# Scores in a ring of three single PSUM banks, every other task in a fourth, and layer norms applied on GpSimd

**Profile.** One profiled execution on the slowest core, in us unless ns is written; L12 is line 12 of the kernel. 1 busy time (PEld: TensorE's weight loads), 2 busy tenths in 40 slices (PEclk: granted clock), 3 DMA queues, 4 the chain that ended last, 5 costly groups with the idle time before them and its releaser, 6 DMA issues.

```text
span 2190.1 us, 38261 instructions
## 1 busy us (share of the span) xinstructions
PE 1811.3 (83%) x12692; PEld 1185.8 (54%) x12692; DVE 1319.0 (60%) x3650; ACT 1211.9 (55%) x2866; POOL 238.9 (11%) x416
## 2 busy tenths in 40 slices
PE   3678888888898888888888898888878888898887
PEld 2445645556565565645556565555645556564555
DVE  2566666566665756666565665756666566665543
ACT  1456556555655556556555555656556565655643
POOL 1010101101010110101001010110101101010100
PEclk8678978989998898988988899888988988998988
DMA  3000000000000000000000000000000000000000
GB/s 96 10 10 6 6 16 1 16 6 12 11 6 12 6 16 6 7 16 1 16 6 12 10 6 12 6 16 6 6 16 1 16 6 12 1 6 6 1 6 5
DMA packets 36632, 23.64 MB, mean 11 GB/s; under 512 B 10976, under 2 KB 35712, under 8 KB 36096
## 3 DMA queue, kind: packets, MB, share of 16 engines
q1 hardware_dynamic: 36352, 20.24, 3.3%
HBM read 16.04 MB, written 4.19 MB: 9 GB/s over the span
## 4 chain that ended last, share of the span: by engine, by line
issue 66%; PE 14%; DVE 7%; POOL 7%; ACT 4%; SPq 0%; POOLq 0%; DMA 0%; DVEq 0%; ACTq 0%
PE psS L959 9%; DVE nm L830 2%; POOL XB L450 2%; POOL rstd L444 2%; PE psT L959 1%; PE psO L959 1%; PE psT L1134 1%; ACT pt L558 1%; POOL rstd L434 1%; POOL ve L441 1%; ACT pr L573 1%; PE psX L959 1%; POOL CTk L474 1%; ACT L620 1%; DVE wc L950 1%
## 5 line engine op out<-in xcount | busy, mean ns | idle before, releaser
L558 ACT ACTIVATE pt<-psT 128x1024 f32<-128x1024 f32 (+1 forms) x256 | 263.2, 1028 | 350.8 <-PE psT L1134 350.6
L830 DVE TENSOR_REDUCE nm<-psS 128x8 f32<-128x1024 f32 (+1 forms) x256 | 303.4, 1185 | 204.2 <-PE psS L959 204.0
L1134 PEld LDWEIGHTS psT<-ident,pr 128*120 128x120 f32 (+1 forms) x2048 | 283.0, 167 | 234.5 <-issue 210.4
L1134 PE MATMUL psT<-ident,pr 128*120 128x128 f32 (+1 forms) x2048 | 351.3, 327 | 53.7 <-ACT pr L576 44.9
L573 ACT ACTIVATE pr<-psS,nm 128x120 f32<-128x120 f32 (+1 forms) x1024 | 289.4, 372 | 117.2 <-DVE nm L830 67.1
L959 PE MATMUL psS<-km,qg 32*128 32x480 f32 (+1 forms) x1024 | 319.1, 707 | 1.8 <-DVE X L808 1.4
L959 PEld LDWEIGHTS psS<-mo_w,hid 128*128 128x128 f32 x2048 | 247.3, 192 | 65.0 <-issue 61.4
L883 DVE SCALAR_TENSOR_TENSOR X<-psS,wgt,X 128x128 f32<-128x128 f32 x512 | 143.9, 343 | 215.9 <-PE psS L959 215.9
L620 ACT ACTIVATE hid<-psS,mo_b 128x512 f32<-128x512 f32 x256 | 179.2, 700 | 170.3 <-PE psS L959 170.2
L959 PE MATMUL psS<-XD,mo_w 128*128 128x512 f32 x512 | 270.3, 633 | 0.3 <-DVE lg L724 0.3
L959 PE MATMUL psS<-mo_w,hid 128*128 128x128 f32 x2048 | 250.0, 275 | 9.2 <-ACT hid L620 9.2
(11 more groups left out here) (152 smaller groups left out, 2164.3 us busy)
## 6 DMA issues: line engine op xcount, KB each, us to landing
X<-in_x SPq DMA_DIRECT2D x16, 256.0 KB, 3.9
out_x<-X SPq DMA_DIRECT2D x16, 256.0 KB, 3.5
ctx_in<-in_ctx SPq DMA_DIRECT2D x16, 240.0 KB, 3.2
msk_in<-in_mask SPq DMA_DIRECT2D x16, 240.0 KB, 2.7
mo_w<-in_mo_w SPq DMA_DIRECT2D x2, 1024.0 KB
ff_w<-in_ff_w SPq DMA_DIRECT2D x1, 768.0 KB
xa_w<-in_xa_w SPq DMA_DIRECT2D x1, 256.0 KB
xb_w<-in_xb_w SPq DMA_DIRECT2D x1, 256.0 KB
```

Of the source, the lines that this page charges most:

```text
L558: nc.scalar.activation(pt[i % 2][0:nk], psT[0:nk].rearrange("p a (h t) -> p (a h) t", t=P), ACT.Copy).then_inc(pt_s, 1)
L830: nc.vector.tensor_reduce(m.rearrange("p (a h) -> p a h", a=2), src, AX_X, ALU.max, negate=True).then_inc(nm_s, 1)
L1134: last = nc.tensor.transpose(psT[0:nk, h // 4, (h % 4) * P:(h % 4 + 1) * P], pr[i % 2][:, h, 0:nk], ident[:])
```

**Timings so far.**

- median of 3 runs: 2186.69 us (2179.6 to 2187.13)
- the profiled execution's own time: 2191.92 us
- its span: 2190.1 us
- granted TensorE clock, mean of the span: 0.881
- PE busy: 1811.3 us (83%), 12692 matmuls
- DVE busy: 1319.0 us (60%)
- ACT busy: 1211.9 us (55%)
- POOL busy: 238.9 us (11%)

**Reference program.**

```python
x = x + cross_attention(layernorm(x), ctx)              # one head over 128 channels, 120 keys
x = x + mixed_attention(layernorm(x))                   # 16 heads of 8 channels, 128 keys; its q, k, v
                                                        # weights are mixed per batch from 4 experts
                                                        # (gate on the mean over tokens, top 2)
x = x + cross_attention_16(layernorm(x), ctx, mask)     # 16 heads, 120 keys, masked scores
x = x + moe(layernorm(x))                               # 8 experts, hidden 256, exact gelu, top 2 per token

def layernorm(x, eps=1e-05):
    m = mean(x, -1); v = var(x, -1)
    return (x - m) / sqrt(v + eps)
```

**Patch.**

- Each unit's scores are two halves of one bank each, in a ring of three banks: half `h` of unit `i` is in bank `(2i + h) % 3`. The first half waits for the probabilities of unit `i - 2`, the second for VectorE's subtraction of unit `i - 1`. VectorE takes the maximum of each half by itself and subtracts in the first before it looks at the second; ScalarE takes the exponentials of the first half first.
- A fourth bank, `psA`, takes all other tasks, now 14 smaller steps, each beside a unit and not in a slot of its own: 16 slots in place of 24. Each task waits for the reader of the task before it.
- The scores of a turn's first unit are issued at the end of the turn before, and ScalarE does an exponential of one column there.
- In all four layer norms GpSimd applies mean and inverse deviation, four `tensor_scalar` of 128x128 per group and norm; VectorE did so before. GpSimd has one small `tensor_tensor` ahead of them.
- In the expert steps `h_bank` and `y_bank` use four single banks. Ranks and weights of the two gates are taken in other slots.

```diff
 
-ORDER = ((1, 0), (1, 1), "ctx", (1, 2), "keys", (1, 3), (1, 4), "scores", (1, 5), "turn", (1, 6), "values",
-         (1, 7), (0, 0), (0, 1), "x", (0, 2), (0, 3), (0, 4), (0, 5), "hidden", (0, 6), "route", (0, 7))
-SLOTS = len(ORDER)
-SLOT = {what: k for k, what in enumerate(ORDER)}
+SLOTS = 2 * UNITS
+BANKS = 3
+TASKS = {"ctx": 1, "x": 2, "keys": 3, "vals": 4, "queries": 5, "scores": 6, "exps": 7, "turn": 8, "sum": 9,
+         "x1": 11, "gate": 12, "weigh": 13, "x3": 14, "route": 15}
 
 
 def unit(k, groups):
 
-    if 0 <= k < SLOTS and isinstance(ORDER[k], tuple) and groups[ORDER[k][0]] is not None:
-        return ORDER[k]
+    if 0 <= k < SLOTS:
+        w, n = 1 - k // UNITS, k % UNITS
+        if groups[w] is not None:
+            return w, n
     return None
+
+
...
     for w in range(2):
         for b in range(GROUP):
-            if groups[w] is not None and SLOT[(w, 2 * b + 1)] + 4 + later == k:
+            if groups[w] is not None and number(w, 2 * b + 1) + 4 + later == k:
...
 
-        psS = [ctx.enter_context(nc.psum_tensor(f"psS{i}", [P, 2, 512], F32)) for i in range(2)]
+        psS = [ctx.enter_context(nc.psum_tensor(f"psS{i}", [P, 512], F32)) for i in range(BANKS)]
...
-        def at_slot(what, half):
-            return psS[SLOT[what] % 2][:, half, :]
+        def score_bank(w, n, h):
+
+            return psS[(2 * number(w, n) + h) % BANKS]
+
+        h_bank = (psS[2], psS[0])
+        y_bank = (psS[1], psA)
 
         consts = sem("consts")
...
             gp.sem_inc(lb_v, GROUP)
             gp.sem_inc(lb_r, GROUP)
+            gp.sem_inc(lb_n, GROUP)
             gp.wait_ge(consts, ALL_CONSTS)
             gp.wait_ge(fold_s, 2)
+
+            def normalise(g, layer):
+
+                gp.wait_ge(ln_r, at(g, "ln_r", layer + 1))
+                nc.gpsimd.tensor_tensor(waited[:], epst[:, 0:1], epst[:, 0:1], ALU.add)
+                for b in range(GROUP):
+                    nc.gpsimd.tensor_scalar(xn[layer][:, b, :], X[layer][:, b, :], mv[layer][:, b, 0:1],
+                                            rstd[layer][:, b:b + 1], ALU.subtract, ALU.mult).then_inc(ln_n, 1)
+
+            def normalise_batch(t, w, b):
+                i = batch(w, b)
+                k = 2 + w
+                gp.wait_ge(lb_r, at(t, "lb_r", i + 1))
+                nc.gpsimd.tensor_tensor(waited[:], epst[:, 0:1], epst[:, 0:1], ALU.add)
+                nc.gpsimd.tensor_scalar(xn[k][:, b, :], X[k][:, b, :], mv[k][:, b, 0:1],
+                                        rstd[k][:, b:b + 1], ALU.subtract, ALU.mult).then_inc(lb_n, 1)
 
...
                         add_bias(0, xb0_s)
                     end = ending(k, 2, groups)
                     if end is not None:
                         rstd_batch(t, *end)
-                    if a is not None and k == SLOT["values"] + 1:
+                        normalise_batch(t, *end)
+                    if a is not None and k == TASKS["sum"] + 1:
                         rstd_of(a, 1)
+                        normalise(a, 1)
                     if j == 2 and a is not None:
 
                         if c is not None:
...
-                    if k == SLOTS - 1:
-                        if d_ is not None:
-                            top_exp(d_, 1)
-                        if a is not None:
-                            top_exp(a, 0)
+                        nc.scalar.activation(XD[:], four(psA), ACT.Copy).then_inc(xds, 1)
+                    if a is not None and k == TASKS["weigh"] + 2:
+                        top_exp(a, 0)
+                    if d_ is not None and k == TASKS["route"] + 1:
+                        top_exp(d_, 1)
                     if d_ is not None and 0 <= j < HN:
                         gelu(t, d_, j)
                     front(a, c, d_, j)
+
+                if c is not None or d_ is not None:
+
+                    nc.scalar.activation(table[:], epst[:, 0:1], ACT.Exp)
 
             def copy_transposed(t, w, n):
...
                 i = number(w, n)
                 nk = (TOK, KEYS)[w]
-                S = psS[SLOT[(w, n)] % 2]
+                act.wait_ge(pt_p, at(t, "pt_p", i - 1))
+                act.wait_ge(sd_s, at(t, "sd_s", i + 1))
+                nc.scalar.activation(pr[i % 2][:, 0:4, 0:nk], sd[i % 2][:, :, 0:nk], ACT.Exp)
                 if w == 0:
-                    act.wait_ge(nm_s, at(t, "nm_s", i + 1))
+                    act.wait_ge(nm_s, at(t, "nm_s", 2 * i + 2))
                 else:
-                    act.wait_ge(nf_s, at(d_, "nf_s", n + 1))
-                act.wait_ge(pt_p, at(t, "pt_p", i - 1))
+                    act.wait_ge(nf_s, at(d_, "nf_s", 2 * n + 2))
                 for r in range(4):
                     h = n % 2 * HALF + 4 + r
-                    nc.scalar.activation(pr[i % 2][:, 4 + r, 0:nk], S[:, 1, r * nk:(r + 1) * nk],
-                                         ACT.Exp, bias=nm[w][:, n // 2, h:h + 1])
-                act.wait_ge(sd_s, at(t, "sd_s", i + 1))
-                nc.scalar.activation(pr[i % 2][:, 0:4, 0:nk], sd[i % 2][:, :, 0:nk], ACT.Exp).then_inc(pr_s, 1)
+                    last = nc.scalar.activation(pr[i % 2][:, 4 + r, 0:nk],
+                                                score_bank(w, n, 1)[:, r * nk:(r + 1) * nk],
+                                                ACT.Exp, bias=nm[w][:, n // 2, h:h + 1])
+                last.then_inc(pr_s, 1)
                 if w == 1 and n % 2 == 1:
                     b = n // 2
                     act.wait_ge(ew_v, at(d_, "ew_v", b + 1))
...
                     act.wait_ge(ctp, at(a, "ctp", 1))
 
                     if not (isinstance(a, int) and a == 0):
                         act.wait_ge(ctk_s, at(a - 1, "ctk_s", 1))
-                    nc.scalar.activation(CT[:, :, 0:KEYS], four(at_slot("ctx", 0))[:, :, 0:KEYS],
-                                         ACT.Copy).then_inc(cts, 1)
+                    nc.scalar.activation(CT[:, :, 0:KEYS], four(psA)[:, :, 0:KEYS], ACT.Copy).then_inc(cts, 1)
+                if k == TASKS["x"]:
                     act.wait_ge(xap, at(a, "xap", 1))
-                    nc.scalar.activation(XA[:], four(at_slot("ctx", 1)), ACT.Copy).then_inc(xas, 1)
-                if k == SLOT["keys"]:
+                    nc.scalar.activation(XA[:], four(psA), ACT.Copy).then_inc(xas, 1)
+                if k == TASKS["keys"]:
                     act.wait_ge(ka_p, at(a, "ka_p", 1))
...
-                    if k == SLOT["route"]:
-                        if d_ is not None:
-                            top2_ranks(d_, 1)
-                        if a is not None:
-                            top2_ranks(a, 0)
+                    if a is not None and k == TASKS["weigh"] + 1:
+                        top2_ranks(a, 0)
+                    if a is not None and k == TASKS["weigh"] + 3:
+                        top2_weights(a, 0)
+                    if d_ is not None and k == TASKS["route"] + 1:
+                        top2_ranks(d_, 1)
                     if d_ is not None and j >= 3 and j % 2 == 1:
                         accumulate(t, d_, (j - 3) // 2)
...
                 nk = (TOK, KEYS)[w]
-                dve.wait_ge(s_p, at(t, "s_p", i + 1))
-                src = psS[SLOT[(w, n)] % 2][:, :, 0:4 * nk].rearrange("p a (h t) -> p a h t", h=4)
-                m = nm[w][:, b, half * HALF:(half + 1) * HALF]
-                nc.vector.tensor_reduce(m.rearrange("p (a h) -> p a h", a=2), src, AX_X, ALU.max,
-                                        negate=True).then_inc(nm_s, 1)
-                dve.wait_ge(nm_s, at(t, "nm_s", i + 1))
+                for h in range(2):
+                    src = score_bank(w, n, h)[:, 0:4 * nk].rearrange("p (h t) -> p h t", h=4)
+                    m = nm[w][:, b, half * HALF + 4 * h:half * HALF + 4 * h + 4]
+                    dve.wait_ge(s_p, at(t, "s_p", 2 * i + h + 1))
+                    nc.vector.tensor_reduce(m, src, AX_X, ALU.max, negate=True).then_inc(nm_s, 1)
+                    if w == 1:
+
+                        dve.wait_ge(nm_s, at(t, "nm_s", 2 * i + h + 1))
+                        nc.vector.tensor_scalar(m, m, floor[:, b:b + 1], None, ALU.min).then_inc(nf_s, 1)
+                    if h == 0:
+                        if w == 1:
+                            dve.wait_ge(nf_s, at(d_, "nf_s", 2 * n + 1))
+                        else:
+                            dve.wait_ge(nm_s, at(t, "nm_s", 2 * i + 1))
+                        dve.wait_ge(pr_s, at(t, "pr_s", i - 1) if i else at(t, "pr_s", 0))
+
+                        nc.vector.tensor_tensor(
+                            sd[i % 2][:, :, 0:nk], src,
+                            m.rearrange("p (h o) -> p h o", o=1).broadcast_to([P, 4, nk]),
+                            ALU.add).then_inc(sd_s, 1)
                 if w == 1:
-
-                    nc.vector.tensor_scalar(m, m, floor[:, b:b + 1], None, ALU.min).then_inc(nf_s, 1)
-                    dve.wait_ge(nf_s, at(d_, "nf_s", n + 1))
```

(140 more changed lines are left out.)

118 lines of the change are left out of this document (39 added, 79 removed).

**Estimate beforehand.** Score stage bound by hand-offs between TensorE, VectorE and ScalarE, not one full engine. 2187 - 55 (turn start) - 75 (slots) - 15 (clock) + 30 (halves, ring) = 2072 us; predicted 2075 us, 8 in 10 between 2000 and 2160 us.

**Outcome.** The edit saved 4.8% of the run time.

The changed kernel takes 2075.85 us (median of 4 runs, 2070.98 to 2096.73) against 2186.91 us: a ratio of 0.9515, 95% interval 0.9444 to 0.9586. Its profiled execution took 2070.98 us, with a span of 2069.2 us.

The account below looks back on a forecast made before the run.

Parts of the forecast that it names:

- the limit: Score stage: bound by hand-offs between TensorE, VectorE and ScalarE; at most about 250 us idle TensorE over sixteen turns.
- the start of a turn: First scores and table load moved behind the last expert: 3 to 4 us saved a turn, 16 times, 55 us.
- the slots: Eight slots no longer take a score-ring bank pair: 0.6 us for each of eight tasks, 5 us a turn, 75 us.
- the clock: TensorE's granted clock: fewer holes may raise it and give 15 us more.
- halves and ring: Score stage: 256 halved maxima, about 0.2 us a unit where VectorE sets the pace, and three-half ring: about 30 us lost.
- the move: Normalisation to nearly idle GpSimd: VectorE loses 0.34 us per normalised batch, GpSimd gets it off the path; no separate term.
- The strongest counter-case: Score matmuls wait for subtraction, tasks for the previous copy: 0.8 us in 256 units, 205 us, about 2262 us; slower 0.11.

**Why the prediction was right, and most of its terms were not.**

**The total.** I forecast 2075 us and 2075.85 us came. The direction, the stage and the limit (a score stage held up by hand-offs, with nothing to be had in the expert stage) were right: TensorE's matmuls took 1811 us before and after, and its idle time fell from 378.8 to 258.2 us. The agreement to a microsecond is luck. The sum was 2187 us less 55 for the start of a turn, 75 for the slots and 15 for the clock, plus 30 for halves and ring. By the kernels measured the first of these is far too large, and the gain of the slots and the loss of the halves are both far too small and cancelled. (By its own price, 0.2 us a unit in 256 units, the last term would have been 51 us.)

**The main cause.** The kernel is faster because a turn has 16 slots and each holds a unit. With eight slots without a unit put back (24 in a turn, the tasks spread over them), and banks, early start, halves and GpSimd left as changed, the kernel took 2289.48 us: 214 us more than the changed one, and slower than the kernel before. I had read single waits of 2.7 and 3.1 us beside the tasks' slots, put 0.6 us on each of eight tasks, and come to 75 us. Two things were missing. In a slot without a unit TensorE has only transposes, values, a task and the output chain of older units to do, and waits at each link of it: over the whole span it was idle 393.3 us with these slots and 258.2 us without. And the granted clock: the same matmuls took 1893.6 us with these slots and 1811.0 us without, at a mean clock of the score stages of 0.788 and 0.843, that is a mix of the levels of 1.2 and 2.4 GHz. I had given the clock 15 us in all; it is 83 us of this effect, over a third.

The changed kernel's own trace agrees that more work lies between the hand-offs, and that they are no faster: a unit's exponentials end later than before (3.9 us after its first maximum begins, on average, against 3.5 us), and yet TensorE's wait for them ahead of the transposes went from 44.9 us to nothing. But the 214 us are likely more than these slots had cost the kernel before: some 58 us of the idle time stood ahead of the tasks' own matmuls, where the kernel before stood 6.7 us. The fourth bank by itself, in the old order, was not measured.

**The hole at a turn's start.** I expected 55 us from issuing the first scores and the table load behind the last expert. With the first scores and the table load put back into their own turn the kernel took 2084.9 us, 9 us more and within the intervals. I counted the removed hole (2.76 us of TensorE, 1.28 us of table load) and not the next wait behind it: the second unit's scores now stand 2.16 us until VectorE has done the first subtraction. Over the whole span TensorE's idle time before the mask matmuls is 55.2 us with the early start and 62.9 us without.

**The halves and the ring.** I charged 30 us for both. The halves alone, put into the kernel before, cost 115 us (2303.61 us); the maximum in two instructions is 19 us of it, and the ring's wait on top adds 25 us. I priced VectorE's fixed time and waits (0.2 us a unit; two maxima of 0.68 us took 0.14 us more than one of 1.22 us) and missed the order: before, one maximum let ScalarE start on one half while VectorE subtracted in the other; with the halves ScalarE waits for maximum and subtraction, and a unit's exponentials end 0.3 us later on average. What that set off is mostly clock: of the 113.6 us between the profiled executions 21.9 us are idle time and 91.7 us the same matmuls at a mean clock of the score stages of 0.783 and not 0.851. What halves and ring cost in the new order of 16 slots was not measured.

**GpSimd.** I called the move free or better, since GpSimd was nearly idle. With the normalisation back on VectorE the kernel took 2042.14 us, 34 us less than the changed one. GpSimd needs 0.80 to 0.83 us for each of these instructions and VectorE 0.37 to 0.43 us. The Trainium skill, page "GPSIMD Engine Reference", section 8, says that for elementwise work the vector engine is about twice as fast, and the trace agrees. TensorE's idle time doesn't show the loss (10.57 us a score stage with GpSimd, 11.05 us without), its clock does (0.843 and 0.882). Why the clock is higher stays open: TensorE's waits for the normalised values were 13.6 us with GpSimd and 12.3 us without, and the values were also computed up to a step later.

**The parts don't simply add.** Halves (115), ring (25) and GpSimd (34) on the old order would make 2361 us; the kernel with all of them, 24 slots and a separate bank for the tasks took 2289.48 us. The 72 us between, worked out and not measured, would be what the fourth bank and the spread tasks give together with the early start, or what the parts' costs overlap. Every part was measured beside one particular set of the others.

**The strongest counter-case** that I named, that the shorter ring and the chained tasks lose 0.8 us a unit, 205 us in all, didn't come about. The waits it names are there, and far smaller: in the changed kernel TensorE stands 61.7 us until subtractions are done and 33.0 us before two of the gate's chained matmuls, under 0.4 us a unit, in part in place of other waits. The ring's wait, put on top of the halves in the old order, cost 25 us, a tenth of a microsecond a unit. The chained tasks by themselves were not measured.

**What to carry to other kernels.**

In a software pipeline whose engines run in order, look for the slots in which the fullest engine gets no new unit of work: here eight such slots uncovered the small hand-offs of the units in flight, and the side tasks were better put beside a unit than in a slot of their own, with a bank found for them. Before a wait is counted as a gain, ask what the engine will wait for next, and before a step is cut into halves, ask which half gives the next engine something to do at once. Work moved to an idle engine isn't free: here the engine was 11% busy, took twice as long for each instruction, and the move cost 34 us.

**What the hardware showed that I had not expected.**

TensorE's clock can cost more than the small waits that go ahead of it. Between the profiled executions the eight slots without a unit cost 135.1 us of idle time and 82.6 us in slower matmuls, the halves in the old order 21.9 and 91.7 us, and the normalisation back on VectorE added 9.2 us of idle time and took 36.1 us off the matmuls.

The groups of eight transposes of probabilities, between 200 and 1980 us of the span, show the two levels: they take 1.09 us at 2.4 GHz and 1.96 us at 1.2 GHz. At the lower level (over 1.6 us) ran 69 of 215 groups before, 64 of 231 after, 91 of 208 with the eight slots without a unit, and 41 of 236 with the normalisation back on VectorE. Where a group ran at the higher level and the next one too, TensorE had stood 1.10 us in all between them in the kernel before, on average; where the next one ran at the lower level, 1.82 us. In the changed kernel these are 0.39 and 1.29 us. Counted over these four kernels, expert stages left out: after less than 1.0 us of idle time between two groups none of 330 ran slower than the one before it, after more than that 91 of 229 did. So idle time of one or two microseconds, in several short waits, went ahead of the falls, though most such times were followed by none. The Trainium skill, page "TensorE: Matmul & The Clock Gate", Part 1, has the same two levels, the lower one after idling, and the rows agree. The expert stage, in which TensorE hardly stands, was at 0.998 to 1.00 before and after.
